# Field-product kernel: weights loaded as 4096-byte rows, turned by one VectorE block transpose and copied into the diagonal blocks

**Profiler page.** One profiled execution on the slowest core, in us unless ns is written; L12 is line 12 of the kernel. 1 busy time (PEld: TensorE's weight loads), 2 busy tenths in 40 slices (PEclk: granted clock), 3 DMA queues, 4 the chain that ended last, 5 costly groups with the idle time before them and its releaser, 6 DMA issues.

```text
span 392.0 us, 680 instructions
## 1 busy us (share of the span) xinstructions
PE 50.9 (13%) x165; PEld 33.3 (8%) x165; DVE 326.5 (83%) x68; ACT 15.9 (4%) x56; POOL 29.7 (8%) x15
## 2 busy tenths in 40 slices
PE   5221212111102110211012111121121000000000
PEld 4111101101001000110001001010010000000000
DVE  4999999999989898898989889898988989893000
ACT  3100000000000000000000000000000000000000
POOL 1998000000000000000000000000000000000000
PEclk9755555555555555555555555555555555555555
DMA  8999999989999999999999999999999999999996
GB/s 286 422 436 426 448 423 449 464 388 458 458 394 464 441 406 455 406 447 464 394 453 406 447 458 400 458 447 400 458 411 447 458 394 453 411 447 458 400 458 285
DMA packets 5987, 167.37 MB, mean 427 GB/s; under 512 B 2272, under 2 KB 2272, under 8 KB 2528
## 3 DMA queue, kind: packets, MB, share of 16 engines
q1 hardware_dynamic: 5840, 167.32, 99.2%
q10 hardware_dynamic: 144, 0.02, 0.0%
HBM read 3.50 MB, written 163.84 MB: 427 GB/s over the span
## 4 chain that ended last, share of the span: by engine, by line
DMA 49%; DVE 32%; issue 10%; PE 0%; DVEq 0%; SPq 0%
DMA out_dram<-ring 48%; DVE ring L161 32%; DMA x_sb<-in_r_inputs_dram 1%; PE xT_ps L208 0%; PE proj_ps L227 0%; DVEq L156 0%; SPq L114 0%
## 5 line engine op out<-in xcount | busy, mean ns | idle before, releaser
L161 DVE TENSOR_TENSOR ring<-x_sb,proj_ps 128x6400 f32<-128x6400 f32 (+3 forms) x67 | 325.8, 4925 | 29.8 <-DMA out_dram<-ring 25.4
L233 PE MATMUL proj_ps<-w_sb,xT 128*128 128x128 f32 (+1 forms) x102 | 37.6, 471 | 260.2 <-DVE ring L161 260.2
L233 PEld LDWEIGHTS proj_ps<-w_sb,xT 128*128 128x128 f32 (+1 forms) x102 | 25.6, 311 | 276.4 <-issue 276.1
L135 POOL TENSOR_TENSOR ring<-x_sb,proj_sb 128x1600 f32<-128x1600 f32 x8 | 28.3, 3580 | 7.7 <-ACT proj_sb L191 7.7
L184 ACT COPY xT<-xT_ps 128x128 f32<-128x128 f32 (+1 forms) x51 | 13.5, 265 | 280.5 <-PE xT_ps L211 280.5
L211 PE MATMUL xT_ps<-ident,x_sb 128*128 128x128 f32 (+1 forms) x51 | 21.6, 423 | 0.0
L211 PEld LDWEIGHTS xT_ps<-ident,x_sb 128*128 128x128 f32 (+1 forms) x51 | 11.2, 220 | 0.5
L227 PE MATMUL proj_ps<-w_first,xT_first 32*128 32x32 f32 x8 | 2.1, 402 | 0.0
L227 PEld LDWEIGHTS proj_ps<-w_first,xT_first 32*128 32x128 f32 x8 | 1.8, 318 | 0.6 <-ACT xT_first L177 0.4
L208 PE MATMUL xT_ps<-ident,x_sb 128*32 128x128 f32 x4 | 1.0, 409 | 4.4 <-DMA x_sb<-in_r_inputs_dram 4.4
L144 DVE MEMSET w_sb<- 128x800 f32 x1 | 0.7, 725 | 1.0 <-PEq L261 1.0
## 6 DMA issues: line engine op xcount, KB each, us to landing
out_dram<-ring SPq DMA_DIRECT2D x19, 7200.0 KB, 35.5
out_dram<-ring SPq DMA_DIRECT2D x1, 6400.0 KB, 26.5
out_dram<-ring SPq DMA_DIRECT2D x1, 5600.0 KB, 18.2
out_dram<-ring SPq DMA_DIRECT2D x3, 1600.0 KB, 8.4
out_dram<-ring SPq DMA_DIRECT2D x1, 4000.0 KB, 12.5
x_sb<-in_r_inputs_dram SPq DMA_DIRECT2D x1, 2400.0 KB, 10.2
out_dram<-ring SPq DMA_DIRECT2D x1, 2400.0 KB, 9.0
x_sb<-in_r_inputs_dram SPq DMA_DIRECT2D x2, 400.0 KB, 4.0
```

Source lines behind the costliest of these rows:

```text
L135: nc.gpsimd.tensor_tensor(out=ring[:, f * ROW:(f + 1) * ROW].rearrange("p (j e) -> p j e", e=E), in0=x_sb[:, 0:ROW].rearrange("p (j e) -> ...
L161: nc.vector.tensor_tensor(out=ring[:, slot * ROW:(slot + fields) * ROW].rearrange("p (i j e) -> p i j e", i=fields, e=E), in0=x_sb[:, x_co ...
L233: last = nc.tensor.matmul(proj_ps[:, bank:bank + rows], xT[0:rows, (n % 2) * P:(n % 2 + 1) * P], w_sb[0:rows, f * E:f * E + rows], start=T ...
```

**Timings so far.**

| what | before |
|---|---|
| time, median of 3 runs | 393.92 us (393.81 to 394.9) |
| profiled execution, its own time / its span | 393.77 us / 392.0 us |
| DMA: bytes moved, mean rate | 167.37 MB, 427 GB/s |
| DMA packets under 512 B | 2272 of 5987 |
| VectorE busy | 326.5 us (83%) |
| VectorE waiting for stores to free the ring | 25.4 us in 15 waits |
| GpSimd busy | 29.7 us (8%) |
| ScalarE busy | 15.9 us (4%) |
| TensorE matmul busy | 50.9 us (13%) |
| x, three tiles: issue, time to landing | 3.66 us, 10.2 us |
| weight loads: issues, time to landing | 1.73 to 3.62 us, 3.4 to 4.1 us |

**Computes.**

```python
x = jnp.reshape(inputs, (-1, field_size, embedding_size))
proj = jnp.einsum('bfe,feg->bfg', x, bilinear_kernel)
out = proj[:, :, None, :] * x[:, None, :, :]
return out.reshape(B, field_size * field_size, embedding_size)
```

**Modification.** The weights are loaded with one 4096-byte row for each field (all 32x32 of it) into 128 partitions of a scratch part of the ring, grouped by the place of the field in its lot, in four DMAs shared by SyncE and ScalarE's queue. VectorE turns the whole scratch with one transpose of 32x32 blocks, so that a partition holds an input element, and ScalarE and GpSimd copy two row groups each into the diagonal blocks of `w_sb`. All of `w_sb` is set to zero by GpSimd. TensorE waits for the copies in place of the loads. VectorE's transpose stands ahead of its first product, and waits for all four loads; ScalarE's copies stand ahead of its copy of the third lot's transposed x.

```diff
--- before.py
+++ after.py
@@ -80,8 +80,12 @@
         x_tile_loaded = sem("x_tile_loaded")
         x_loaded = sem("x_loaded")
         w_first_loaded = sem("w_first_loaded")
+        w_raw_zero = sem("w_raw_zero")
         w_zero = sem("w_zero")
         w_loaded = [sem(f"w_loaded{i}") for i in range(GROUP)]
+        w_turned_ready = sem("w_turned_ready")
+        w_placed_act = sem("w_placed_act")
+        w_placed_pool = sem("w_placed_pool")
         ident_zero = sem("ident_zero")
         ident_ready = sem("ident_ready")
         transposed = sem("transposed")
@@ -92,7 +96,23 @@
         pool_filled = sem("pool_filled")
         stored = [sem(f"stored{s}") for s in range(IN_FLIGHT)]
 
+
+
+        w_raw = ring[:, (RING - 2) * ROW:(RING - 2) * ROW + E * E]
+        w_turned = ring[:, (RING - 1) * ROW:(RING - 1) * ROW + E * E]
+        w_whole = w.rearrange("f e g -> f (e g)")
         w_fields = w_sb[:, :].rearrange("e (f g) -> e f g", g=E)
+        w_first_fields = w_first[:, :].rearrange("e (f g) -> e f g", g=E)
+
+        def load_weights(eng, i):
+            count = len(range(i, F, GROUP))
+            eng.dma_start(w_raw[i * E:i * E + count, :], w_whole[i:F:GROUP, :]).then_inc(w_loaded[i], 16)
+
+        def place_weights(copy, i):
+
+            count = len(range(i, F, GROUP))
+            return copy(w_fields[i * E:(i + 1) * E, i:F:GROUP, :],
+                        w_turned[i * E:(i + 1) * E, 0:count * E].rearrange("e (j g) -> e j g", g=E))
 
         with nc.Block() as block:
 
@@ -100,10 +120,9 @@
             def _(sp):
                 sp.dma_start(x_sb[:, 0:HEAD], x_rows[:, 0:HEAD]).then_inc(x_head_loaded, 16)
                 sp.dma_start(x_sb[:, HEAD:ROW], x_rows[:, HEAD:ROW]).then_inc(x_tile_loaded, 16)
-                sp.wait_ge(w_zero, 2)
-                for i in range(GROUP):
-                    sp.dma_start(w_fields[i * E:(i + 1) * E, i:F:GROUP, :],
-                                  w_rows[:, i:F:GROUP, :]).then_inc(w_loaded[i], 16)
+                sp.wait_ge(w_raw_zero, 2)
+                load_weights(sp, 2)
+                load_weights(sp, 3)
                 sp.dma_start(x_sb[:, ROW:TILES * ROW], x_rows[:, ROW:TILES * ROW]).then_inc(x_loaded, 16)
 
                 for c, (a, b) in enumerate(chunks):
@@ -123,11 +142,20 @@
 
             @block.gpsimd
             def _(pool):
-                nc.gpsimd.memset(w_sb[:, HEAD:ROW], 0.0).then_inc(w_zero, 1)
+                nc.gpsimd.memset(w_raw[:, E * E // 2:E * E], 0.0).then_inc(w_raw_zero, 1)
+                nc.gpsimd.memset(w_sb[:, :], 0.0).then_inc(w_zero, 1)
                 nc.gpsimd.memset(ident[:, :], 0.0).then_inc(ident_zero, 1)
                 pool.wait_ge(ident_zero, 1)
                 nc.gpsimd.affine_select(out=ident[:, :], in_=ident[:, :], compare_op=ALU.not_equal, fill=1.0,
                                         base=0, pattern=[[-1, P]], channel_multiplier=1).then_inc(ident_ready, 1)
+                pool.wait_ge(w_zero, 1)
+                pool.wait_ge(w_turned_ready, 1)
+
+                pool.wait_ge(ident_ready, 1)
+                place_weights(nc.gpsimd.tensor_copy, 0).then_inc(w_placed_pool, 1)
+                pool.wait_ge(w_placed_pool, 1)
+                place_weights(nc.gpsimd.tensor_copy, 1).then_inc(w_placed_pool, 1)
+                pool.wait_ge(w_placed_pool, 2)
                 pool.wait_ge(x_head_loaded, 16)
                 pool.wait_ge(x_tile_loaded, 16)
                 for k, f in enumerate(pool_fields):
@@ -141,7 +169,12 @@
 
             @block.vector
             def _(dve):
-                nc.vector.memset(w_sb[:, 0:HEAD], 0.0).then_inc(w_zero, 1)
+                nc.vector.memset(w_raw[:, 0:E * E // 2], 0.0).then_inc(w_raw_zero, 1)
+                for i in range(GROUP):
+                    dve.wait_ge(w_loaded[i], 16)
+
+                nc.vector.transpose(out=w_turned.rearrange("e (j g) -> e g j", g=E),
+                                    in_=w_raw.rearrange("j (e g) -> j g e", g=E)).then_inc(w_turned_ready, 1)
                 dve.wait_ge(x_head_loaded, 16)
                 dve.wait_ge(x_tile_loaded, 16)
                 freed = 0
@@ -168,8 +201,10 @@
 
             @block.scalar
             def _(act):
-                act.dma_start(w_first[:, :].rearrange("e (f g) -> e f g", g=E),
-                              w_rows[:, 0:GROUP, :]).then_inc(w_first_loaded, 16)
+                act.dma_start(w_first_fields, w_rows[:, 0:GROUP, :]).then_inc(w_first_loaded, 16)
+                act.wait_ge(w_raw_zero, 2)
+                load_weights(act, 0)
+                load_weights(act, 1)
                 for n, (a, b) in enumerate(lots):
                     half = (n % 2) * 512
                     act.wait_ge(transposed, n + 1)
@@ -180,6 +215,11 @@
                     if n >= HEAD_LOTS + 2:
 
                         act.wait_ge(projected, n - 1)
+                    if n == HEAD_LOTS:
+                        act.wait_ge(w_zero, 1)
+                        act.wait_ge(w_turned_ready, 1)
+                        place_weights(nc.scalar.copy, 2).then_inc(w_placed_act, 1)
+                        place_weights(nc.scalar.copy, 3).then_inc(w_placed_act, 1)
                     rows = (b - a) * E
                     nc.scalar.copy(xT[0:rows, (n % 2) * P:(n % 2 + 1) * P],
                                    xT_ps[0:rows, half:half + P]).then_inc(xT_ready, 1)
@@ -243,8 +283,8 @@
                     if n + 1 < len(lots):
                         transpose(n + 1)
                     if n == HEAD_LOTS:
-                        for i in range(GROUP):
-                            pe.wait_ge(w_loaded[i], 16)
+                        pe.wait_ge(w_placed_act, 2)
+                        pe.wait_ge(w_placed_pool, 2)
                     project(n)
```

**Effect.** Change in run time: +0.54%.

The changed kernel took 396.57 us (median of 5 runs, 396.27 to 397.05) against 393.92 us before: 2.65 us more by the medians, ratio 1.0054 with a 95% interval of 1.0031 to 1.0077, which is 1.2 to 3.0 us (this ratio is not that of the two medians, which is 1.0067). It is slower, clear of the noise, by about 0.6%; a forecast of "same" means within 2%. The profiled execution took 396.57 us, with a span of 394.8 us (392.0 before).

What follows compares the result with a forecast made beforehand. The prediction took the stores to bound the kernel in steady state, the change acting only on the first 25 us. 393.9 - 0.3 (DMA gain) + 0.6 (later GpSimd), rounded up for the transpose, gave 394.3 us, range 392.8 to 396.6.

Steps and rivals of the forecast that it cites:

- When the weights land: Weight loads at the kernel's start: the last raw weights were estimated to land at 5.0 to 5.5 us.
- What the transpose takes: VectorE's block transpose ahead of its first product: estimated at 1.1 to 2 us for 1024 columns.
- The sum: Whole kernel: 393.9 - 0.3 + 0.6, rounded up a little for the transpose, gives 394.3 us.
- about 0.6 in the middle: GpSimd's products, after the diagonal blocks are copied: start 0 to 1.3 us later, about 0.6 us as the middle.
- The late end of 9.3 us for the copies: Copies into the diagonal blocks on ScalarE and GpSimd: claimed done at 7.1 to 9.3 us.
- The time near 397 us: Whole kernel: a transpose several times slower than assumed would give about 397 us; slower was given 0.28.
- That 1.0 to 1.6 us of DMA work goes away: DMA engines, 2 to 6 us: 50 rows of 4096 bytes replacing 1600 128-byte pieces save 1.0 to 1.6 us.
- That at most 0.3 us of the DMA gain is kept: Fourth store, near 24 us: DMA engines run dry before it, so at most 0.3 us of the gain is kept.
- That a delay of the supply is paid at the end: Fourth store waits for GpSimd's fourth product; GpSimd's later start, about 0.6 us, was added to the kernel's time.
- The copies: Filling the diagonal blocks: two ScalarE copies near 0.47 us each, two GpSimd copies at least 0.4 us each.

**Why the prediction was too low: the right waits, the wrong sizes.**

**Main cause.** The changed kernel is 2.65 us slower because VectorE's block transpose, with its wait for the weights, stands ahead of VectorE's first product and ahead of the blocks that GpSimd's fields need, and the DMA engines have nothing to store meanwhile. The first product moved from 6.12 to 9.12 us and the fourth store from 24.13 to 26.97 us; the span grew by 2.8 us. The DMA engines stood nearly idle from 11.4 to 13.4 us and from 20.8 to 21.6 us, 2.8 us in all. With the transpose alone taken out, the loads and the copies left in, the kernel took 394.31 us. The kernel before took 394.07 us in the runs timed beside it and the changed kernel 396.57 us: the transpose and the wait that VectorE has for its sake are 2.3 of 2.5 us.

**When the weights land: this step failed.** The prediction estimated 5.0 to 5.5 us for the last raw weights; VectorE's wait for them ended at 7.16 us, 1.7 us beyond the late end. The last of these loads had been issued by 2.44 us, so 4.7 us lay between its issue and the end of the wait. The loads of 128-byte pieces had landed 3.4 to 4.1 us after the start of their issue, the last of them, from 3.1 us on, at 6.5 to 7.2 us. Issued a microsecond sooner and in rows of 4096 bytes, the weights were there hardly sooner, if at all. How much of this is due to the 0.8 MB of x issued just ahead of them was not tried.

**What the transpose takes: at the edge.** The prediction allowed 1.1 to 2 us for 1024 columns; it took 2.05 us, 2.0 ns a column, while a 512-column memset of the same engine took 0.485 us, 0.95 ns a column. The Trainium skill, Vector Engine (DVE) Microarchitecture Reference, section The reshape front-end and per-opcode configuration, says the transpose sustains one element per cycle and lane, and VectorE: DVE Perf Modes, section Specifications, has a clock of 0.96 GHz; an estimate from these is 1.07 us. This trace shows about twice that for fp32 blocks read and written with a stride of 32 elements. Whether the stride or the element size does it was not tried.

**The sum.** The first product moved by 3.0 us where 0.1 to 1.4 was given, the first use of the placed weights by 2.79 us, and GpSimd by 2.84 us where 0 to 1.3 was given. The mis-sized term was "about 0.6 in the middle"; it measured 2.8. Against the middles of its two parts, 1.9 us of the excess is the landing and 0.5 us the transpose; they stand in series (land, turn, copy, project), so the errors added up. The late end of 9.3 us for the copies does not follow from the terms given, which come to 5.5 + 2 + 0.94 = 8.4 us; the copies ended at 10.4 us. The forecast of 394.3 us was 2.3 us too low. That the time fell inside the range at all, by 0.03 us, is luck: the largest delay that the prediction's own terms allow, 1.4 us, gives 395.3 us, and no term filled the space from there to 396.6. The time near 397 us was foreseen only for a transpose several times slower than assumed, which it was not.

**That 1.0 to 1.6 us of DMA work goes away: wrong, and it cost nothing.** The prediction took the low rate from 2 to 6 us (321 GB/s) for the price of the 128-byte pieces. With the row loads the rate there was 311 GB/s, and 331 GB/s with the row loads alone, so the pieces were not what held it down. The DMA engines' share in that stretch fell from 1.15 to 1.06, some 0.4 us of work. The three tiles of x did land 1.1 us sooner, but they were issued 1.2 us sooner.

**That at most 0.3 us of the DMA gain is kept: the number held, the reason is not shown.** The prediction said that a backlog of 0.13 MB at the fourth store caps the gain. With the row loads alone, nothing waiting for them, the kernel was 0.33 us faster (ratio 0.9991, 0.9983 to 1.0), and it had moved 0.12 MB (0.3 us) more by 24.13 us. The saving was itself about 0.3 us, so nothing shows what would have become of a larger one.

**That a delay of the supply is paid at the end: right, and on more paths than named.** The prediction tied the end to the fourth store, which waits for GpSimd. Holding GpSimd alone back by 2.9 us cost 2.49 us. But holding VectorE alone back by 3.0 us cost 2.36 us, with the fourth store on time: the DMA engines then stood idle before VectorE's first and third store. The two delays together, in the changed kernel, cost hardly more (2.5 us) than either alone.

**The copies: right.** Two ScalarE copies took 1.04 us together (0.94 predicted), GpSimd's two 1.10 us (at least 0.8).

**What to carry to other kernels.**

In a kernel bound by its stores, look for the moments early on when the queue of transfers is nearly empty: count the bytes moved by the issue of each store against the bytes issued. Here a supply 2.9 to 3.0 us late, on either of the engines that fill the early stores, cost 2.4 to 2.5 us at the end. A faster load is no gain if it needs a further step on the engine that makes the first output. Before counting on a saving from fewer and larger packets, ask what else could hold the rate down in that stretch: here 1564 packets fewer saved about 0.3 us, and the weights were there hardly sooner, if at all. Moving the transpose behind VectorE's first product was not tried; holding GpSimd alone back cost 2.49 us, so the wait for the placed weights would have to become shorter as well.

**What the runs showed of the hardware.**

- A 32x32-block transpose of 128x1024 fp32 on VectorE took 2.05 us.
- 1564 packets less (the weights' 128-byte pieces, 0.2 MB in all) took about 0.3 us off the kernel (0.33 us by the medians, interval 0 to 0.7). The DMA share from 2 to 6 us was 1.10 to 1.15 in the three profiles with the pieces and 1.06 to 1.08 in the three with rows, the rates 315 to 321 and 311 to 331 GB/s.
- After the issue of the third store at 20.92 us, with VectorE held back, the DMA engines moved nothing up to 21.6 us: about 0.7 us from issue to the first bytes.
- The granted TensorE clock was 0.52 in the profile of the kernel before: 1.00 up to 15 us, then 0.50 from 16 us on, the lower of its two levels (1.2 GHz). TensorE had been busy for 7.7 us of the first 15 us and did no matmul from 15 to 18 us. It was 1.00 throughout in the profiles of the changed kernel and of the two runs made from it. It made no difference here: of the 21 runs of the kernel before, the 12 with a mean of 1.00 have a median of 394.35 us and the 9 with 0.52 one of 394.05 us; of the 11 without the transpose, 7 at 1.00 have 394.32 us and 4 at 0.52 394.23 us.
